# The last layer norm's root moves from GpSimd to ScalarE, its reciprocal and product to VectorE

### What is the reference?

```python
def _layer_norm(t, gamma, beta):
    mu = jnp.mean(t, axis=-1, keepdims=True)
    var = jnp.mean(jnp.square(t - mu), axis=-1, keepdims=True)
    return (t - mu) * jax.lax.rsqrt(var + LN_EPS) * gamma + beta
...
    moe_out = jnp.einsum('bseh,bse->bsh', expert_out, sparse)
    return _layer_norm(x + moe_out, gamma, beta)
...
h = h + _L0_ffn_ref(_layernorm(h, axis=-1), ...)
```

### What was edited?

ScalarE takes the square root of variance plus epsilon, in its body for the next block, before it normalises the input rows. VectorE takes the reciprocal and forms minus mean times reciprocal at the start of its body for the next block. GpSimd's body is gamma and beta alone. The other lines are buffers, semaphores and the waits that go with them.

```diff
     def gpsimd(pool):
-        pool.memset(half[:], -0.5).then_inc(init, 1)
-        pool.wait_ge(init, 1)
         pool.wait_ge(w_in, 32)
...
-        def body(n, s, i, nt):
-            pool.wait_ge(ves, n + 1)
-            need(pool, ns, n - 3)
-            pool.tensor_tensor(rs3[:, s, 0:nt], ve[:, 0:nt], half[:, 0:nt], ALU.pow).then_inc(rsd, 1)
-            pool.wait_ge(rsd, n + 1)
-            pool.tensor_tensor(nm3[:, s, 0:nt], nmean[:, s % 2, 0:nt], rs3[:, s, 0:nt], ALU.mult).then_inc(nms, 1)
-            if not is_block(n, [0]):
-                affine(n - 1, (s - 1) % S, 4)
-        blocks(pool, body, S)
-        affine(NBLK, 0, 3)
+        blocks(pool, lambda n, s, i, nt: affine(n, s, nt), S)
...
+        def deviation(n, s, nt):
+            act.wait_ge(ags, n + 2)
+            need(act, nms, n - 1)
+            act.activation(dev[:, s % 2, 0:nt], mv[:, 0:nt, 1], ACT.Sqrt, bias=p.col(C_EPS)).then_inc(rs, 1)
+
...
             if not is_block(n, [NBLK]):
                 diagonals(n + 1, s + 1, 4)
+            if not is_block(n, [0]):
+                deviation(n - 1, (s - 1) % S, 4)
             act.wait_ge(h_in[s], landed(i, nt))
...
         blocks(act, body, S)
+        deviation(NBLK, 0, 3)
         normal(NBLK, 0, 3)
...
+        def scales(n, s, nt):
+            dve.wait_ge(rs, n + 1)
+            need(dve, ns, n - 3)
+            dve.reciprocal(rs3[:, s, 0:nt], dev[:, s % 2, 0:nt]).then_inc(rcp, 1)
+            dve.wait_ge(rcp, n + 1)
+            dve.scalar_tensor_tensor(out=nm3[:, s, 0:nt], in0=mv[:, 0:nt, 0], scalar=-1.0, in1=rs3[:, s, 0:nt],
+                                     op0=ALU.mult, op1=ALU.mult).then_inc(nms, 1)
+
...
             if not is_block(n, [NBLK]):
                 diagonals(n + 1, s + 1, 4)
+            if not is_block(n, [0]):
+                scales(n - 1, (s - 1) % S, 4)
             dve.wait_ge(wsum, n + 1)
...
             ins.then_inc(sts, 1)
+            need(dve, nms, n)
             need_apart(dve, sts, n + 1, tick_v)
             for t, rows in tiles(nt):
                 ins = dve.bn_aggr(mv[0:rows, t], st6[0:rows, t])
             ins.then_inc(ags, 1)
-            dve.wait_ge(ags, n + 2)
-            need(dve, rsd, n)
-            need(dve, nms, n - 1)
-            dve.tensor_scalar(nmean[:, s % 2, 0:nt], mv[:, 0:nt, 0], -1.0, None, ALU.mult)
-            dve.tensor_scalar(ve[:, 0:nt], mv[:, 0:nt, 1], LN_EPS, None, ALU.add).then_inc(ves, 1)
             if not is_block(n, [0, 1]):
                 residual(n - 2, (s - 2) % S, i - 1 if s < 2 else i, 4)
         blocks(dve, body, S)
+        scales(NBLK, 0, 3)
```

More of the change, by code:

```diff
@@ L2226, in finish @@
     dgb = p.sb("second_diagonals", [128, 2, 4, 128], F32, c)
-    nmean = p.sb("neg_mean3", [128, 2, 4], F32, c)
     pw = [p.ps(f"weighted{k}", [128, 4, 256], F32, c) for k in range(2)]
@@ L2231, in finish @@
     mv = p.sb("mv3", [128, 4, 2], F32, c)
-    ve = p.sb("ve3", [128, 4], F32, c)
+    dev = p.sb("deviation3", [128, 2, 4], F32, c)
     rs3 = p.sb("rstd3", [128, S, 4], F32, c)
     nm3 = p.sb("neg_mean_rstd3", [128, S, 4], F32, c)
-    half = p.sb("half3", [128, 4], F32, c)
-    (init, w_in, zr, first, second, wsum, rsum, sts, ags, ves, rsd, nms, ns, gb, ys, zd, tick_v, tick_t) = p.sems(
-        p.ctx, "i", "init w_in zr first second wsum rsum sts ags ves rsd nms ns gb ys zd tick_v tick_t")
+    (w_in, zr, first, second, wsum, rsum, sts, ags, rs, rcp, nms, ns, gb, ys, zd, tick_v, tick_t) = p.sems(
+        p.ctx, "i", "w_in zr first second wsum rsum sts ags rs rcp nms ns gb ys zd tick_v tick_t")
     h_in = p.sems(p.ctx, "i", "h_in0 h_in1 h_in2 h_in3")
```

### Where does the old version spend its time?

The page is one execution under the profiler, slowest core; times in us unless marked ns, Lnnn a source line. Parts: engine busy times, 40 slices in busy tenths (PEclk is TensorE's granted clock), DMA queues, the critical chain, the costliest instruction groups (busy, mean ns, idle before and its releaser), DMA issues. The chain is left out here.

```text
span 2105.0 us, 51848 instructions
## 1 busy us (share of the span) xinstructions
PE 1519.3 (72%) x12472; PEld 1020.9 (48%) x12473; DVE 1461.0 (69%) x3645; ACT 1389.0 (66%) x3984; POOL 1171.6 (56%) x1918
## 2 busy tenths in 40 slices
PE   1999993785565565565379888688882999994663
PEld 1999992441111111111134444345541988884553
DVE  0555556897777777777556666788886777774996
ACT  0222221542999999999689998477771776664885
POOL 2333330004666666666255555277776788885897
PEclk9999996896555555555555555555555999997886
DMA  5434320000212222222254543554443555554785
GB/s 173 164 161 183 155 100 35 1 1 27 94 71 72 85 81 71 81 85 71 73 121 141 152 141 114 163 159 152 158 136 106 136 142 141 144 147 137 221 271 161
DMA packets 183980, 254.10 MB, mean 121 GB/s; under 512 B 28154, under 2 KB 147243, under 8 KB 180208
## 3 DMA queue, kind: packets, MB, share of 16 engines
q1 hardware_dynamic: 136256, 192.53, 29.9%
q0 software_dynamic: 19840, 39.17, 5.2%
q10 hardware_dynamic: 27808, 21.50, 3.2%
HBM read 140.66 MB, written 107.86 MB: 118 GB/s over the span
## 5 line engine op out<-in xcount | busy, mean ns | idle before, releaser
L984 ACT ACTIVATE exps_summed<-s,neg_shift 128x197 f32<-128x197 f32 x1184 | 482.7, 479 | 34.4 <-POOL neg_shift L851 33.1
L1021 DVE TENSOR_REDUCE score_max<-s 128x788 f32 (+2 forms) x320 | 284.7, 894 | 108.2 <-PE s L925 96.2
L984 ACT ACTIVATION_READ_ACCUMULATOR exps_summed<-s,neg_shift (+1 forms) x1184 | 305.1, 261 | 0.0
L1383 ACT ACTIVATE exps<-st,scalars 128x788 f32<-128x788 f32 (+1 forms) x320 | 246.3, 894 | 17.0 <-PE st L1292 16.9
L2064 POOL DMA_INDIRECT expert_sums<-y_tile,row_places x216 | 215.6, 998 | 59.5 <-issue 28.8
L380 PE MATMUL mm<-w_tok,x_transposed 128*112 128x192 f32 x1344 | 238.7, 328 | 0.0
L324 ACT COPY x_transposed<-tp 128x672 f32<-128x672 f32 x112 | 80.5, 719 | 237.6 <-PE tp L371 237.6
L357 POOL TENSOR_SCALAR x_patches<-x_tile 112x768 f32<-112x768 f32 x112 | 93.1, 831 | 220.2 <-PE tp L371 181.7
L380 PEld LDWEIGHTS mm<-w_tok,x_transposed 128*112 128x112 f32 x1344 | 214.5, 178 | 0.2
L925 PE MATMUL s<-k_int,qk_int 16*128 16x197 bf16 x768 | 98.9, 355 | 139.0 <-ACT exps_summed L984 126.6
L1203 POOL TENSOR_SCALAR probs<-exps 128x788 bf16<-128x788 f32 (+1 forms) x160 | 130.1, 819 | 102.1 <-ACT exps L1383 101.8
(11 more groups left out here) (416 smaller groups left out, 4554.7 us busy)
## 6 DMA issues: line engine op xcount, KB each, us to landing
x_tile<-in_x SPq DMA_DIRECT2D x24, 1568.0 KB
z_tile<-listed_rows SPq DMA_DIRECT2D x108, 196.0 KB
v_ints<-v_slots SPq DMA_DIRECT2D x32, 480.0 KB, 2.5
v_slots_in<-v_ints SPq DMA_DIRECT2D x32, 480.0 KB, 3.7
q_ints<-qk_int SPq DMA_DIRECT2D x32, 295.5 KB, 2.8
k_ints<-k_int SPq DMA_DIRECT2D x32, 295.5 KB, 2.6
q_shifted<-q_ints SPq DMA_DIRECT2D x32, 295.5 KB, 3.7
k_ones<-k_ints SPq DMA_DIRECT2D x32, 295.5 KB, 4.4
```

The source lines that it names most:

```text
L984: act.activation(gone[:, v % 2, k], ps[v % 3][:, k, 0:SEQ], ACT.Exp, scale=alpha, bias=nb[:, s, to:to + 1], accum_out=p.lsum[:, bass.ds(n ...
L1021: dve.tensor_reduce(columns(m, u), src, op=ALU.max, axis=AXL.X).then_inc(max_done, 1)
L1383: act.activation(ex[:, v % 4, 0:size(u)], src, ACT.Exp, scale=alpha, bias=p.col(C_LNSA)).then_inc(e_ready, 1)
```

### How fast was the old version?

| quantity | value |
|---|---|
| median of 3 runs | 2108.25 us (2107.53 to 2109.03) |
| profiled execution | 2106.74 us, span 2105.0 us |
| last stage, first `res` sum to the end of the span | 1946.3 to 2105.0 us |
| window 1982 to 2007 us (25.00 us): VectorE busy | 23.95 us |
| same window: GpSimd busy | 23.43 us |
| same window: ScalarE busy | 19.93 us |
| same window: TensorE busy | 14.31 us |
| same window: mean busy share of the DMA engines | 0.89 (269 GB/s) |

### Faster or slower?

Slower: a run takes 1.4% more time than it did.

The changed kernel took 2138.82 us (median of 6 runs, 2136.07 to 2141.73) against 2108.64 us for the kernel before (6 runs). The ratio is 1.0143, with a 95% interval of 1.013 to 1.0156: 30 us slower. The profiled execution took 2140.93 us, with a span of 2139.2 us.

The account below looks back on a forecast made before the run. After the change a ring of product, normalisation, gamma, residual sum and beta was to bound the last stage at 6.8 us a block. Steady blocks +21 us, table load +1.3, fill -1.5, tail -2: about +18 us, 2126 us, range 2104 to 2138.

Parts of the forecast that it names:

- GpSimd's ring: Last stage before the change: GpSimd's power (1.6 us), product, gamma and beta set the pace, 5.8 us a block.
- By busy time all would fit in 5.3 us a block: Last stage after the change: counting busy time alone, every engine would fit in 5.3 us a block.
- The last sum falls into gamma and pushes beta: Last stage: VectorE's residual sum moves from beside the power into gamma, counted 0.95 us between gamma and beta.
- The product falls into beta: Last stage: VectorE's new small product, about 0.2 us, reads two SBUF tiles and falls into GpSimd's beta pass.
- the ring of 6.8 us: Last stage: product 0.2, normalisation 1.84, gamma 1.8, residual sum 0.95, beta 1.8, handovers 0.2: 6.8 us a block.
- +21: Steady part of the last stage: 22 blocks, each +0.95 us, cost 21 us.
- +1.3: ScalarE's one table load for the added root costs 1.3 us.
- -1.5: Fill of the last stage: gains some 1.5 us.
- -2: Tail of the last stage, where no power stands behind the last blocks: gains some 2 us.
- The way to the other side: Late normalisation puts gamma after the sum, product between gamma and beta: 5.55 us a block, 2101 us; held less likely.

### Why was the prediction right in its direction and too low in its size?

Main cause of the measured outcome: in the changed kernel VectorE's last sum (`y_rows`, two tiles from SBUF) and its first diagonals (the identity from SBUF, scaled by a gate weight, four a block) run against GpSimd's gamma and beta. The sum holds beta, and beta holds the diagonals, and with them the product that the next normalisation waits for. A block takes 7.17 us on average instead of 5.75, which over 22 blocks is +31 us, where the kernel as a whole lost 30. With the sum and the diagonals reading from PSUM instead, and the moved work, its order and its waits left as they are, the kernel took 2102.2 us: 36.6 us less than the changed kernel, and 5.5 us less than the kernel before. (That run adds a fixed pattern in place of the residual rows.)

- **The engine ahead of the change.** The prediction said that before the change a block is paced by GpSimd's ring (power, product, gamma, beta), with VectorE's neg_mean held until beta ends. That stands. With the diagonals read from PSUM in the kernel before, they took 0.25 us more, neg_mean's hold took that much less, and the time stayed at 2108.56 us, against 2107.75 us. But the sum held the power too: the power took 1.61 to 1.72 us in the steady blocks, where the last sum had begun some 0.15 us before it, and 0.86 us (for 3 elements instead of 4) in the last block, where it was issued 0.07 us before the sum.
- **By busy time all would fit in 5.3 us a block.** The changed kernel's new instructions are indeed short when nothing holds them: root 0.28, reciprocal 0.16, product 0.16 us. It did not matter. A budget of busy times has no term for two engines that may not run at once.
- **The last sum falls into gamma and pushes beta.** Right: the sum, issued while gamma runs, ends 0.82 us after it (0.95 was counted), and beta takes 2.40 us instead of 1.81. One reading was off: the prediction put the sum's 1.73 us at the end of the stage at 0.87 over its free length, but that sum takes 0.96 us free, so it was 0.77 over. With that sum's second operand in PSUM the changed kernel took 2116.61 us in one run, some 22 us less.
- **The product falls into beta.** Wrong in the steady blocks, because the diagonals stand ahead of it and take the hold; it took 0.16 us there. It is held only where they don't wait for beta: 1.55 us for the last full block of the changed kernel, where no diagonals are left to build, 0.53 us with the diagonals from PSUM, 1.15 us with the sum from PSUM too.
- **The step that failed: the ring of 6.8 us had no term for the diagonals.** The prediction added up a block from product, normalisation, gamma, last sum, beta and handovers, as if the four diagonals between the last sum and the product ran free. In fact one of the four waits for beta (up to 1825 ns), and the group ends 0.67 us after beta. With the diagonals alone read from PSUM the block fell from 7.21 to 6.28 us and the kernel to 2119.22 us, 20 us less. The sign had been there: neg_mean has nearly the form of a diagonal, one tile from SBUF and a scalar (a constant there, a column here), and it was held in every steady block. The prediction named the reading of two SBUF tiles as the only reason for a hold, which neg_mean does not do.
- **The size.** 22 blocks at +1.42 us are +31.3 us, where 22 at +0.95 had been summed to +21. (The prediction's terms, +21, +1.3, -1.5 and -2, make +18.8, which it gave as about +18.) Of the 0.47 us between, 0.37 is the ring (7.17 on average, 7.21 in a steady block, against 6.8), 0.05 the period before (5.75 on average, not 5.8), and 0.05 the rounding down from 6.8 less 5.8 to 0.95. In a steady block beta's end comes 0.27 us sooner after gamma than counted (0.82 + 1.66 us against 0.95 + 1.8), but the product starts only 0.79 us after beta, behind the diagonals (0.67 us) and the reciprocal. The fill lost 1.5 us, its table load of 1.28 us included, where a gain of 0.2 had been counted; the tail gained 3.1 instead of 2. The median, 2138.82 us, lies 0.8 us above the range's upper end.
- **The way to the other side** was a phase in which gamma starts after the last sum; its block of 5.55 us was given without a sum. It did not come: in steady blocks ScalarE waits 2.24 us for the product, so its own length never delays gamma.

The two effects do not add. The diagonals from PSUM save 0.93 us a block, the sum from PSUM 0.9 us, both 1.5 us. They share a part: with the sum from PSUM two of the four diagonals already pass before beta holds the third, so that the product ends 0.57 us after beta, where it ended 0.95 us after it in the changed kernel. With the diagonals from PSUM too it ends 0.02 us after beta, and less is left to save.

The Trainium skill, page "SBUF — State Buffer", section "Who interferes with whom", states that a VectorE instruction with two SBUF inputs contends with a GpSimd instruction that reads SBUF, that a VectorE instruction in a two-port mode contends with GpSimd, and that whoever issues first has the shared ports for the whole instruction; it names `tensor_scalar` among those that can be in such a mode. This case's traces agree: the two-tile sum grew from 0.96 to 2.10 us, the `tensor_scalar` diagonals from 0.87 to 2.41 us for four. The Trainium skill, page "VectorE: DVE Perf Modes", section "Mode 2×_2P — use both read ports for one tensor", asks for an SBUF source. The diagonals from PSUM agree: not one of them was held, the longest took 351 ns against 1825. I can't show from these runs that this mode, and not some other property of an SBUF source, is what is held. An SBUF source alone is not enough: with diagonals and sum from PSUM the reciprocal, one tile from SBUF, took 0.17 us in the middle of beta.

### What carries over to other kernels?

Before moving work off GpSimd, list VectorE's instructions that read two SBUF tiles or scale one, and see what GpSimd runs beside each; a slow but small instruction (here the power on 4 elements a partition) can be the slot in which the others pass: beside it four diagonals took 0.87 us. Count a held instruction's time as a wait, not as work, and look at its form, the operation and where it reads from: what has a like form may be held too when it comes to stand in the same place. A copy of a constant operand in a spare PSUM bank takes an instruction out of this exclusion, at 0.06 us for each of these 128-element instructions. Whether it would have been enough to put reciprocal and product ahead of the diagonals was not run.

### What did the runs show that I had not expected?

- VectorE's scaling of one SBUF tile by a column was held by GpSimd's pass for up to 1825 ns (median 275), and never when its source was in PSUM (318 to 351 ns, median 335).
- In the steady blocks the two engines took turns at an instruction's end: the last sum, issued during gamma, went ahead of beta, though GpSimd issued beta 0.08 us after gamma's end. Beta (2.40 us) then had to wait for the sum, and the first diagonal for beta, with the other three behind it.
- Holding is periodic and stable. In the changed kernel sum, beta and diagonals have lengths within 0.1 us of 2.1, 2.4 and 2.4 us in every block from 1964 us on but the last two, so an unlucky order does not average out.
